# A three-layer compressed interaction network on one core: where SyncE issues the transfers of the symmetric pairs, and where ScalarE makes the second pair tile

## The chip, the cores and the metric

One core of a Trainium2 chip runs the whole kernel. The metric is device time in microseconds (us) of one execution, inputs and output in the chip's memory. Lower is better.

## What is computed

`r_x` has 2048 samples of 32 fields by 32 features. Each of three layers multiplies every row of its input h with every row of x, feature by feature, mixes the products with a weight matrix, adds a bias and applies relu:

```python
z = jnp.einsum('bhd,bmd,ohm->bod', h, x, W.reshape(O, H, F))
z = jax.nn.relu(z + b[None, :, None])
if i < n_layers - 1:
    half = O // 2
    h, direct = (z[:, :half, :], z[:, half:, :])
else:
    direct = z
```

Layer 0 has h = x (32 rows) and 128 outputs, layer 1 has 64 rows of h and 128 outputs, layer 2 has 64 rows and one output. The 64 + 64 + 1 direct outputs of a sample, summed over its 32 features, are the result (2048 x 129). All of it is in float32; the kernel splits the operands of layer 1 into a high and a low part.

## The kernel before, in words

**Tiling.** 16 samples by 32 features are a chunk of 512 columns; there are 128 chunks (`NC`), four of them (`BUFS`) make group i, and four groups make one g. Within a group k counts 0 to 3, and c = 4i + k. Every engine runs its own `step(g, s, k)` once per chunk in this order, and waits on semaphores for the others. The order is written out by hand.

**Layer 0** uses that products x_a x_b are symmetric. Distances 0 to 15 between a and b are 512 products of a chunk, made by VectorE (L690) from a copy of x in PSUM and rotated rows from DRAM, and multiplied by TensorE (L414, 8 records a chunk). Distance 16 has only 16 products a sample, so those of a whole group are made once: SyncE loads `xa` and `xb` for the next group with 8 transfers (`load_pairs`, L233), GpSimd multiplies them (`product16`, L337) in its step of k = 1, ahead of that chunk's other work, ScalarE rounds them into `pairA` (`round16`, L553, k = 1), GpSimd takes the remainder (`low16`, L342, behind its last operation of k = 1), and ScalarE builds a second tile `pairB` for the group's last two chunks with three copies (`second16`, L561 and L563). TensorE reads one of the tiles in one matmul a chunk (L422), the last of layer 0. The semaphores are `s_x16` (pairs landed), `s_p16` (product made), `s_b16` (second tile made) and `s_z0` (layer 0 of a chunk done).

**Layer 1** of a chunk is 2048 products in 16 tiles, in six units named P, R, Q, S, A, C. VectorE makes them (`mult`, L698, and `mult_dp`, L711), ScalarE rounds each unit to its high part (`cast`, L515, and `cast_dp`, L520), the low part is made by GpSimd for P, R, Q and S (`low`, L347: P and R of 2048 columns, Q and S of 1024) and by VectorE for A and C (`low_dp`, L716). TensorE takes three matmuls a tile (L441), 48 a chunk, in the order A, P, C, R, Q, S, and then layer 0 of chunk c + 2. Each unit has one buffer.

**From layer 0 to layer 1.** ScalarE's `out0` (L526) writes relu of layer 0 into `direct` and raises `s_r0`. SyncE then spreads h with three transfers into `hbs` (`spread_hb`, L226), ScalarE copies that to PSUM as hb (`copy_hb`, L542) and goes on to `cast("P", c)`; hb is one operand of the products R, S and C. In step c, SyncE waits for `out0` of chunk c + 1 and spreads it.

**SyncE's queue** issues nearly every transfer, one after another, and a wait holds up all that stands behind it. In step c before the change it issues: the spread of chunk c + 1 (L226), x for chunk c + 3 (L213, 4 transfers), rows of chunk c + 8 from the input to a scratch tensor in DRAM (L206, `copy_rows`), their repetition for chunk c + 7 (L209, `repeat_rows`), the upper rotated rows of chunk c + 2 (L221, 4), at k = 0 the 8 pair transfers of group i + 1 (L233), the lower rotated rows of chunk c + 4 (L217, 4), and at k = 3 four more of x for layer 2 (L237).

**Layer 2** takes two operations of TensorE a group (L452, in step k = 0 behind unit A) and once in four groups another (L458, k = 1).

Of the kernel before, what the change touches and what calls it, by code (L numbers as in the profile page):

```python
# [13 lines left out]
BUFS = 4  # L14
# [3 lines left out]
def cin_kernel(nc, r_x, W0, b0, W1, b1, W2, b2, out):  # L18
# [15 lines left out]
    NC = B // CB  # L34
    NS = NC // BUFS
# [17 lines left out]
    with ExitStack() as ctx:  # L53
# [75 lines left out]
        s_rows = sem("rows_written")  # L129
# [72 lines left out]
        @block.sync  # L202
        def _(sp):
            def copy_rows(c, half, done):
                dst = rows_of(c, F * half, F * half + F).rearrange("f (b d) -> f b d", d=D)
                sp.dma_start(dst, x_in[c:c + 1].rearrange("a f b d -> (a f) b d")).then_inc(done, 16)  # L206

            def repeat_rows(c):
                sp.dma_start(rows_of(c, F, 2 * F), rows_of(c, 0, F)).then_inc(s_rep, 16)  # L209

            def load_x4(c):
                for q in range(4):
                    sp.dma_start(x4[Q * q:Q * q + Q, :], rows_of(c, 0, F)).then_inc(s_x4, 16)  # L213

            def load_lo(c, k):
                for q in range(4):
                    sp.dma_start(xlo[Q * q:Q * q + Q, k, :, :], windows(c, q)).then_inc(s_xlo[k], 16)  # L217

            def load_hi(c, k):
                for q in range(4):  # L220
                    sp.dma_start(xhi[Q * q:Q * q + Q, k % 2, :, :], windows(c, 4 * T0 + q)).then_inc(s_xhi[k % 2], 16)  # L221

            def spread_hb(c, k):
                sp.wait_ge(s_r0, c + 1)
                for dst, src, rows in ((0, Q, Q), (Q, 0, H), (3 * Q, 0, Q)):
                    sp.dma_start(hbs[dst:dst + rows, :], direct[H + src:H + src + rows, k, :]).then_inc(s_hbs, 16)  # L226

            def load_pairs(g):
                for q, pair in enumerate((0, 0, 0, 1)):
                    for dst, row in ((xa, 0), (xb, G)):  # L230
                        c = BUFS * g + 2 * pair
                        src = xc[c:c + 2, row:row + G, :].rearrange("k i n -> i k n")
                        sp.dma_start(dst[Q * q:Q * q + Q, :], src).then_inc(s_x16, 16)  # L233

            def load_xq(i, s):
                for k in range(BUFS):
                    sp.dma_start(v[Q * k:Q * k + Q, s, :], rows_of(BUFS * i + k, 0, F)).then_inc(s_xq, 16)  # L237

            def store_z2(g):
                sp.wait_ge(s_z2s, g + 1)  # L240
                for s in range(SLABS):
                    sp.dma_start(z2rows[bass.ds(LOAD * g + BUFS * s, BUFS), :],
                                 z2s[Q * s:Q * s + BUFS, :]).then_inc(s_z2d, 16)

            def step(g, s, k):
                i = SLABS * g + s
                c = BUFS * i + k
                if 1 <= c < NC - 1:
                    spread_hb(c + 1, (k + 1) % BUFS)
                if c + 3 < NC:  # L250
                    sp.wait_ge(s_xps, c + 3)
                    load_x4(c + 3)
                if c + 7 < NC:
                    sp.wait_ge(s_rows, 16 * (c + 7 - BUFS) + 16)
                    if c + 8 < NC:
                        copy_rows(c + 8, 0, s_rows)
                    sp.wait_ge(s_rep, 16 * c + 48)
                    repeat_rows(c + 7)
                elif c + 7 == NC:
                    sp.wait_ge(s_rep, 16 * (NC - BUFS))  # L260
                if c + 2 < NC:
                    sp.wait_ge(s_p1["R"], c + 1)
                    load_hi(c + 2, k)
                if k == 0 and (i + 1 < NS):
                    sp.wait_ge(s_p16, i + 1)
                    load_pairs(i + 1)
                if c == 0:
                    sp.wait_ge(s_used["S"], 1)
                    sp.wait_ge(s_wl, 2)
                    load_lo(BUFS - 1, BUFS - 1)  # L270
                if c + BUFS < NC:
                    sp.wait_ge(s_p1["S"], c + 1)
                    sp.wait_ge(s_dp, 2 * c + 2)
                    sp.wait_ge(s_p1["Q"], c + 1)
                    load_lo(c + BUFS, k)
                if k == 3:
                    if g >= 1:
                        sp.wait_ge(s_z2s, g)
                    load_xq(i, s)
                if k == 3 and s == 0 and (i >= 1):  # L280
                    store_z2(g - 1)

            for half in range(2):
                copy_rows(0, half, s_first)
            for c in range(1, BUFS):
                copy_rows(c, 0, s_top)
            sp.wait_ge(s_first, 32)
            load_x4(0)
            load_lo(0, 0)
            sp.wait_ge(s_top, 16 * (BUFS - 1))  # L290
            load_pairs(0)
            for c in range(1, BUFS):
                copy_rows(c, 1, s_slab)
            load_hi(0, 0)
            sp.wait_ge(s_xps, 1)
            load_x4(1)
            sp.wait_ge(s_slab, 16 * (BUFS - 1))
            load_lo(1, 1)
            load_hi(1, 1)
            sp.wait_ge(s_xps, 2)  # L300
            load_x4(2)
            load_lo(2, 2)
            for c in range(BUFS, 2 * BUFS):
                copy_rows(c, 0, s_rows)
            sp.wait_ge(s_rows, 16 * BUFS)
            for c in range(BUFS, 2 * BUFS - 1):
                repeat_rows(c)
            chunks(step)
            last = LOAD * (NG - 1)
            sp.wait_ge(s_z2d, 16 * SLABS * (NG - 1))  # L310
            sp.dma_start(z2c[0:last, :], z2rows[0:last, :]).then_inc(s_z2c, 16)
            sp.wait_ge(s_z2s, NG)
            for s in range(SLABS):
                sp.dma_start(z2c[last + BUFS * s:last + BUFS * s + BUFS, :],
                             z2s[Q * s:Q * s + BUFS, :]).then_inc(s_z2c, 16)

            sp.wait_ge(s_otc, 5)
            sp.dma_start(out.rearrange("(p j) o -> p j o", j=CB), outT[:, :, :]).then_inc(s_out, 16)
            sp.wait_ge(s_out, 16)
# [185 lines left out]
        def _(act):  # L505
            def copy_x(c):
                act.wait_ge(s_x4, 64 * c + 64)
                if c >= 1:
                    act.wait_ge(s_p0, c)
                nc.scalar.copy(xps[:, :], x4[:, :]).then_inc(s_xps, 1)  # L510
# [44 lines left out]
            def second16(g, q):  # L555
                if q == 0:
                    act.wait_ge(s_l16, g + 1)
                    if g >= 1:
                        act.wait_ge(s_z0, g * BUFS)
                if q < 2:  # L560
                    nc.scalar.copy(pairB[Q * q:Q * q + Q, :], prod16[3 * Q:P, :])  # L561
                else:
                    nc.scalar.copy(pairB[3 * Q:P, :], pairA[3 * Q:P, :].bitcast(F32)).then_inc(s_b16, 1)  # L563
# [13 lines left out]
            def step(g, s, k):  # L577
                i = SLABS * g + s
                c = BUFS * i + k
                pairs = i + 1 < NS  # L580
                if c == 0:
                    out0(1, 1)
                    copy_ha(1, 1)
                    copy_x(2)
                    copy_hb(1)
                    for q in range(3):
                        second16(0, q)
                    return
                cast("P", c)
                cast_dp("A", c)  # L590
                cast("R", c)
                if k == 2 and s == 0 and (i >= 1):
                    out2(g - 1)
                out1(c - 1, (k - 1) % BUFS, i + (k - 1) // BUFS)
                if c + 1 < NC:
                    out0(c + 1, (k + 1) % BUFS)
                cast_dp("C", c)
                if k == 2 and pairs:
                    second16(i + 1, 0)
                if c + 2 < NC:  # L600
                    copy_x(c + 2)
                cast("Q", c)
                if c + 1 < NC:
                    copy_ha(c + 1, (k + 1) % BUFS)
                if k == 1 and pairs:
                    round16(i + 1)
                if k == 2 and pairs:
                    second16(i + 1, 1)
                cast("S", c)
                if k == 2 and pairs:  # L610
                    second16(i + 1, 2)
                if c + 1 < NC:
                    copy_hb(c + 1)

# [193 lines left out]
```

## Time and profile before

| what | value |
|---|---|
| median of 3 executions | 2174.18 us (2167.41 to 2180.2) |
| the profiled execution, its own time | 2178.8 us |
| its span | 2177.0 us |
| mean granted clock of TensorE | 0.962 |
| busy: PE, DVE, POOL, ACT | 92%, 86%, 85%, 74% |
| mean busy share of the DMA engines (their main queue) | 77.1% |

Of the profiled execution 1.8 us lie outside its span. PE is TensorE, DVE is VectorE, ACT is ScalarE, POOL is GpSimd, and SPq is SyncE's queue, whose instructions are DMA issues. A row of the timeline gives start, duration, engine, line, operation and tiles, and in square brackets how long the engine was idle ahead of it and on whom it waited. TensorE's records overlap, so their busy share says little; the distance between the starts of the same matmul in consecutive chunks says more. "Granted clock" is 1.00 at 2.4 GHz and 0.5 at 1.2 GHz.

### The profile page before, as it was taken

Reading aid. Unit: us, or ns where it says so; the run is one execution under the profiler, and the core shown is the slowest. Engines: PE = TensorE matmul, PEld = TensorE weight load, DVE = VectorE, ACT = ScalarE, POOL = GpSimd, SP = SyncE. Lnnn points to the kernel's source line nnn. Section 1 sums busy time; section 2 is a strip of 40 time slices with the busy share of each in tenths; the row PEclk is TensorE's granted clock in tenths of the full one; section 3 lists DMA queues with packets and bytes.
Section 4 is the critical chain, followed back from the end, with each engine's and each line's share of the span. In section 5 each row is a group of like instructions: output and inputs, shape, how many; then the busy total and the mean of one; then the engine's idle time right before and its main releaser. Section 6 shows DMA issues by size and latency. Waiting matters only on the chain.

```text
span 2177.0 us, 23773 instructions
## 1 busy us (share of the span) xinstructions
PE 2003.8 (92%) x7512; PEld 1415.5 (65%) x7512; DVE 1862.0 (86%) x1340; ACT 1613.2 (74%) x1811; POOL 1847.2 (85%) x584
## 2 busy tenths in 40 slices
PE   6899999999999999998999999999999999999997
PEld 2566676666676666766666666667666667666665
DVE  6788988888888889888899888898888898888986
ACT  4677777777877777777777777787777787777875
POOL 0888889888898888898888988889988889888896
PEclk9999999999999999999999999999999999999999
DMA  8877877778777878777787777877777977788871
GB/s 191 188 181 176 200 162 175 168 181 195 178 168 174 180 173 195 163 169 173 176 200 169 174 173 173 192 179 181 173 180 170 205 171 164 172 175 189 184 160 54
DMA packets 287870, 381.31 MB, mean 175 GB/s; under 512 B 109504, under 2 KB 109504, under 8 KB 287488
## 3 DMA queue, kind: packets, MB, share of 16 engines
q1 hardware_dynamic: 286832, 378.20, 77.1%
q10 hardware_dynamic: 912, 1.59, 0.2%
q8 instruction: 60, 0.98, 0.2%
q14 instruction: 66, 0.54, 0.1%
HBM read 345.53 MB, written 17.84 MB: 167 GB/s over the span
## 4 chain that ended last, share of the span: by engine, by line
PE 58%; SPq 16%; POOL 15%; DMA 5%; issue 3%; ACT 2%; DVE 1%; ACTq 0%; POOLq 0%; DVEq 0%
PE z L441 43%; PE z L414 14%; POOL prodl L347 13%; SPq L233 6%; DMA xb<-x_chunks 4%; SPq L213 3%; SPq L221 3%; SPq L226 2%; POOL prod L337 2%; SPq L206 1%; ACT direct L526 1%; PE z L422 1%; SPq L209 1%; POOL pairA L342 1%; PE uz L458 0%
## 5 line engine op out<-in xcount | busy, mean ns | idle before, releaser
L347 POOL TENSOR_TENSOR prodl<-prod,prodh 128x2048 fp32r<-128x2048 f32 x508 | 1763.2, 3508 | 45.0 <-ACT prodh L515 42.3
L441 PE MATMUL z<-prodh,w1Th 128*128 128x512 f32 x2032 | 831.4, 409 | 143.5 <-POOL prodl L347 140.5
L515 ACT CAST prodh<-prod 128x2048 fp32r<-128x2048 f32 x508 | 753.0, 1483 | 265.1 <-PE z L441 156.2
L441 PE MATMUL z<-prodl,w1Th 128*128 128x512 f32 x2032 | 814.7, 401 | 0.0
L441 PE MATMUL z<-prodh,w1Tl 128*128 128x512 f32 x2032 | 812.2, 400 | 0.0
L441 PEld LDWEIGHTS z<-prodh,w1Th 128*128 128x128 f32 x2032 | 396.1, 195 | 311.7 <-POOL prodl L347 170.8
L414 PE MATMUL z<-prod,w0T 128*128 128x512 f32 x1024 | 460.1, 592 | 1.5 <-DVE prod L690 1.5
L441 PEld LDWEIGHTS z<-prodh,w1Tl 128*128 128x128 f32 x2032 | 395.2, 194 | 87.4
L441 PEld LDWEIGHTS z<-prodl,w1Th 128*128 128x128 f32 x2032 | 396.6, 195 | 80.6
L716 DVE TENSOR_TENSOR prodl<-dp,prodh 128x1024 fp32r<-128x1024 f32 x254 | 309.6, 1219 | 135.3 <-ACT prodh L520 135.3
L414 PEld LDWEIGHTS z<-prod,w0T 128*128 128x128 f32 x1024 | 193.6, 189 | 196.7 <-issue 185.0
L698 DVE TENSOR_TENSOR prod<-hb,xhi 128x2048 f32<-128x2048 f32 x128 | 292.2, 2283 | 31.7 <-POOL prodl L347 31.0
L698 DVE TENSOR_TENSOR prod<-ha,xhi 128x2048 f32<-128x2048 f32 x128 | 292.2, 2283 | 28.8 <-POOL prodl L347 21.2
L690 DVE TENSOR_TENSOR prod<-xps,xlo 128x2048 f32<-128x2048 f32 x128 | 292.3, 2284 | 13.8 <-DMA xlo<-x_chunks 10.1
L337 POOL TENSOR_TENSOR prod<-xa,xb 128x512 f32<-128x512 f32 x32 | 41.1, 1286 | 265.3 <-DMA xb<-x_chunks 265.3
L520 ACT CAST prodh<-dp 128x1024 fp32r<-128x1024 f32 x254 | 255.6, 1006 | 0.3 <-DVE dp L711 0.3
L526 ACT ACTIVATE direct<-z,biases_and_qsel 128x512 f32<-128x512 f32 x128 | 88.2, 689 | 194.6 <-PE z L422 194.6
L698 DVE TENSOR_TENSOR prod<-hb,xlo 128x1024 f32<-128x1024 f32 x128 | 155.7, 1216 | 73.0 <-POOL prodl L347 73.0
L711 DVE TENSOR_TENSOR dp<-hb,xlo 128x1024 f32<-128x1024 f32 x127 | 156.5, 1233 | 4.4
L698 DVE TENSOR_TENSOR prod<-ha,xlo 128x1024 f32<-128x1024 f32 x128 | 155.5, 1215 | 0.0
L711 DVE TENSOR_TENSOR dp<-ha,xlo 128x1024 f32<-128x1024 f32 x127 | 155.3, 1223 | 0.0
L533 ACT COPY ha<-direct 64x512 f32<-64x512 f32 x256 | 149.5, 584 | 4.7
(75 smaller groups left out, 815.6 us busy)
## 6 DMA issues: line engine op xcount, KB each, us to landing
xlo<-x_chunks SPq DMA_DIRECT2D x512, 256.0 KB, 6.8
xhi<-x_chunks SPq DMA_DIRECT2D x512, 256.0 KB, 4.6
x<-x_chunks SPq DMA_DIRECT2D x512, 64.0 KB, 2.0
hbs<-direct SPq DMA_DIRECT2D x252, 64.0 KB, 2.8
hbs<-direct SPq DMA_DIRECT2D x126, 128.0 KB, 2.8
x_chunks<-in_r_x_dram SPq DMA_DIRECT2D x132, 64.0 KB, 2.4
xa<-x_chunks SPq DMA_DIRECT2D x128, 64.0 KB, 4.0
xb<-x_chunks SPq DMA_DIRECT2D x128, 64.0 KB, 3.6
```

The lines of the kernel that those rows point to most:

```text
L233: sp.dma_start(dst[Q * q:Q * q + Q, :], src).then_inc(s_x16, 16)
L347: nc.gpsimd.tensor_tensor(prodl[:, tiles(n), :], prod1[:, tiles(n), :], prodh[:, tiles(n), :].bitcast(F32), ALU.subtract).then_inc(s_lo[n], 1)
L414: nc.tensor.matmul(z0[:, :], w0T[:, t, :], prod0[:, t, :], start=(t == 0), stop=False)
L441: mm = nc.tensor.matmul(z1[:, :], w, p, start=first and t == FIRST[n] and m == 0, stop=last and t == FIRST[n] + COUNT[n] - 1 and m == len( ...
L515: nc.scalar.copy(prodh[:, tiles(n), :], prod1[:, tiles(n), :]).then_inc(s_hi[n], 1)
L520: nc.scalar.copy(prodh[:, tiles(n), :], dp[:, :, :]).then_inc(s_dh, 1)
L526: nc.scalar.activation(direct[:, k, :], z0[:, :], RELU, bias=b0s[:, :]).then_inc(s_r0, 1)
L533: last = nc.scalar.copy(h1[0][H * half:H * half + H, :], direct[H:O, k, :])
L690: nc.vector.tensor_tensor(prod0[:, :, :], xps[:, :].unsqueeze(1).broadcast_to([P, T0, C]), xlo[:, k, :, :], ALU.mult).then_inc(s_p0, 1)
L698: nc.vector.tensor_tensor(prod1[:, tiles(n), :], h1[SIDE[n]][:, :].unsqueeze(1).broadcast_to([P, COUNT[n], C]), x_of(n, k), ALU.mult).then ...
L711: nc.vector.tensor_tensor(product, h1[SIDE[n]][:, :].unsqueeze(1).broadcast_to([P, COUNT[n], C]), x_of(n, k), ALU.mult).then_inc(s_dp, 1)
L716: nc.vector.tensor_tensor(prodl[:, tiles(n), :], dp[:, :, :], prodh[:, tiles(n), :].bitcast(F32), ALU.subtract).then_inc(s_lo[n], 1)
```

## The change

```diff
--- before.py
+++ after.py
@@ -245,15 +245,19 @@
             def step(g, s, k):
                 i = SLABS * g + s
                 c = BUFS * i + k
+                if c + 7 < NC:
+                    sp.wait_ge(s_rows, 16 * (c + 7 - BUFS) + 16)
+                    if c + 8 < NC:
+                        copy_rows(c + 8, 0, s_rows)
+                if k == 0 and (i + 1 < NS):
+                    sp.wait_ge(s_p16, i + 1)
+                    load_pairs(i + 1)
                 if 1 <= c < NC - 1:
                     spread_hb(c + 1, (k + 1) % BUFS)
                 if c + 3 < NC:
                     sp.wait_ge(s_xps, c + 3)
                     load_x4(c + 3)
                 if c + 7 < NC:
-                    sp.wait_ge(s_rows, 16 * (c + 7 - BUFS) + 16)
-                    if c + 8 < NC:
-                        copy_rows(c + 8, 0, s_rows)
                     sp.wait_ge(s_rep, 16 * c + 48)
                     repeat_rows(c + 7)
                 elif c + 7 == NC:
@@ -261,9 +265,6 @@
                 if c + 2 < NC:
                     sp.wait_ge(s_p1["R"], c + 1)
                     load_hi(c + 2, k)
-                if k == 0 and (i + 1 < NS):
-                    sp.wait_ge(s_p16, i + 1)
-                    load_pairs(i + 1)
                 if c == 0:
                     sp.wait_ge(s_used["S"], 1)
                     sp.wait_ge(s_wl, 2)
@@ -595,20 +596,18 @@
                 if c + 1 < NC:
                     out0(c + 1, (k + 1) % BUFS)
                 cast_dp("C", c)
-                if k == 2 and pairs:
-                    second16(i + 1, 0)
                 if c + 2 < NC:
                     copy_x(c + 2)
+                if k == 0:
+                    second16(i, 2)
+                elif k >= 2 and pairs:
+                    second16(i + 1, k - 2)
                 cast("Q", c)
                 if c + 1 < NC:
                     copy_ha(c + 1, (k + 1) % BUFS)
                 if k == 1 and pairs:
                     round16(i + 1)
-                if k == 2 and pairs:
-                    second16(i + 1, 1)
                 cast("S", c)
-                if k == 2 and pairs:
-                    second16(i + 1, 2)
                 if c + 1 < NC:
                     copy_hb(c + 1)
 
```

SyncE's step now begins with the row copy (L206) and, at k = 0, the eight pair transfers, and only then waits for `s_r0` and spreads h. Nothing is added or removed on the queue. ScalarE's three copies into `pairB` stood in one step, k = 2; now the first stands in the step of k = 2, the second in that of k = 3, and the third in the step of k = 0 of the group that uses the tile, each between `copy_x` and the cast of Q. In the changed file the lines of ScalarE's helpers and of the other engines' are higher by one (L347 is L348), and from VectorE's on lower by one.

On SyncE, at the seam between k = 3 and k = 0 of a group, before (x is x4, v is the operand of layer 2, xa and xb are the pair tiles):

```order
L237 DMA v<-x_chunks 32x512 x3
L226 DMA hbs<-direct 32x512 [waits layer0_out_ready]
L226 DMA hbs<-direct 64x512
L226 DMA hbs<-direct 32x512
L213 DMA x<-x_chunks 32x512 [waits x_in_psum]
L213 DMA x<-x_chunks 32x512 x3
L206 DMA x_chunks<-in_r_x_dram 512x1x32 [waits rows_written]
L209 DMA x_chunks<-x_chunks 16x1024 [waits rows_repeated]
L221 DMA xhi<-x_chunks 32x4x512 [waits prod1_ready_R]
L221 DMA xhi<-x_chunks 32x4x512 x3
L233 DMA xa<-x_chunks 32x1x512 [waits prod16_ready]
```

and with the change:

```order
L237 DMA v<-x_chunks 32x512 x3
L206 DMA x_chunks<-in_r_x_dram 512x1x32 [waits rows_written]
L233 DMA xa<-x_chunks 32x1x512 [waits prod16_ready]
L233 DMA xb<-x_chunks 32x1x512
L233 DMA xa<-x_chunks 32x1x512
L233 DMA xb<-x_chunks 32x1x512
L233 DMA xa<-x_chunks 32x1x512
L233 DMA xb<-x_chunks 32x1x512
L233 DMA xa<-x_chunks 32x1x512
L233 DMA xb<-x_chunks 32x1x512
L226 DMA hbs<-direct 32x512 [waits layer0_out_ready]
L226 DMA hbs<-direct 64x512
```

The pair transfers stood behind 13 issues of their step and behind the wait for `out0` (layer0_out_ready); now they stand behind one issue and ahead of that wait.

On ScalarE, the step of k = 2 from `out0` to the copy of hb, before:

```order
L526 ACTIVATE direct<-z,biases_and_qsel 128x512 [waits sums_ready,z0_done]
L520 CAST prodh<-dp 128x1024 [waits unit_used_C,dp_ready]
L561 CAST pairB<-prod 32x512 [waits z0_done,pairA_ready]
L510 COPY xps<-x 128x512 [waits prod0_ready,x_in]
L515 CAST prodh<-prod 128x1024 [waits unit_used_Q,prod1_ready_Q]
L533 COPY ha<-direct 64x512 [waits prod1_ready_Q,layer0_out_ready]
L533 COPY ha<-direct 64x512
L561 CAST pairB<-prod 32x512
L515 CAST prodh<-prod 128x1024 [waits unit_used_S,prod1_ready_S]
L563 CAST pairB<-pairA 32x512
L542 COPY hb<-hbs 128x512 [waits hb_spread,dp_ready,prod1_ready_S]
```

and with the change:

```order
L527 ACTIVATE direct<-z,biases_and_qsel 128x512 [waits sums_ready,z0_done]
L521 CAST prodh<-dp 128x1024 [waits unit_used_C,dp_ready]
L511 COPY xps<-x 128x512 [waits prod0_ready,x_in]
L562 CAST pairB<-prod 32x512 [waits z0_done,pairA_ready]
L516 CAST prodh<-prod 128x1024 [waits unit_used_Q,prod1_ready_Q]
L534 COPY ha<-direct 64x512 [waits prod1_ready_Q,layer0_out_ready]
L534 COPY ha<-direct 64x512
L516 CAST prodh<-prod 128x1024 [waits unit_used_S,prod1_ready_S]
L543 COPY hb<-hbs 128x512 [waits hb_spread,dp_ready,prod1_ready_S]
```

One of the three copies is left in this step, behind the copy of x; the other two stand at the same place in the next two steps.

## Rows read from the trace of the kernel before

**Rows 1.** Waits of all engines: engine, line, releaser, us in total, times, longest.

```profile
POOL prod L337 <- DMA xb<-x_chunks: 265.3, 32, 35.5
PE z L441 <- POOL prodl L347: 140.5, 39, 9.7
POOL prodl L347 <- ACT prodh L515: 42.3, 75, 1.6
```

**Rows 2.** The chain that ended last, one group: start, duration, what.

```profile
1048.33 0.52 SPq L226
...
1055.53 0.56 SPq L233
...
1059.93 2.91 DMA xb<-x_chunks
...
1062.92 1.29 POOL prod L337
1064.21 4.50 POOL prodl L347
```

**Rows 3.** Timeline of TensorE in the same group: layer 0's last matmul, then the stall.

```profile
1046.78 0.79 PE L422 MATMUL z<-pairA,w16c 128*128 128x512 f32 x1
...
1062.58 0.79 PE L422 MATMUL z<-pairB,w16c 128*128 128x512 f32 x1
...
1068.76 0.50 PE L441 MATMUL z<-prodh,w1Th 128*128 128x512 f32 x1 [4.02 <-POOL prodl L347]
```

**Rows 4.** The chain one group earlier: layer 1 behind a stall, then undisturbed.

```profile
1001.99 12.60 PE z L441 x42
...
1018.24 10.97 PE z L441 x48
```

**Rows 5.** Stretch behind that stall: window, us, busy of five engines, clock, DMA.

```profile
1002.00:1008.00 6.00, 6.00 (x14) 4.79 (x15) 4.86 (x3) 0.60 (x2) 6.00 (x2) 0.51 0.99 226
```

**Rows 6.** Timeline of TensorE in the last group, which loads no pairs.

```profile
2123.93 0.79 PE L422 MATMUL z<-pairB,w16c 128*128 128x512 f32 x1
2138.48 0.79 PE L422 MATMUL z<-pairB,w16c 128*128 128x512 f32 x1
```

**Rows 7.** Timeline of GpSimd: the products of groups 1, 2 and 31.

```profile
60.15 1.26 POOL L337 TENSOR_TENSOR prod<-xa,xb 128x512 f32<-128x512 f32 x1 [35.54 <-DMA xb<-x_chunks]
125.80 1.30 POOL L337 TENSOR_TENSOR prod<-xa,xb 128x512 f32<-128x512 f32 x1 [6.74 <-DMA xb<-x_chunks]
2058.55 1.27 POOL L337 TENSOR_TENSOR prod<-xa,xb 128x512 f32<-128x512 f32 x1 [5.68 <-DMA xb<-x_chunks]
```

**Rows 8.** Timeline of SyncE's queue: first and last issues of k = 3.

```profile
1033.62 2.82 SPq L226 DMA_DIRECT2D hbs<-direct  x3
...
1043.73 1.82 SPq L237 DMA_DIRECT2D v<-x_chunks  x4
```

**Rows 9.** Transfers of L226: us from issue to landing.

```profile
DMA to landing us min/median/max: 1.9/2.8/6.9
```

**Rows 10.** Timeline of ScalarE: hb and unit P of chunk 4i + 1; a copy to pairB.

```profile
1019.90 0.62 ACT L561 CAST pairB<-prod 32x512 fp32r<-32x512 f32 x1
...
1053.73 0.59 ACT L542 COPY hb<-hbs 128x512 f32<-128x512 f32 x1 [0.78 <-DMA hbs<-direct]
1054.89 1.92 ACT L515 CAST prodh<-prod 128x2048 fp32r<-128x2048 f32 x1 [0.56 <-DVE prod L698]
```

**Rows 11.** Timeline of GpSimd: two chunks without a gap.

```profile
1028.29 27.79 POOL L347 TENSOR_TENSOR prodl<-prod,prodh 128x2048 fp32r<-128x2048 f32 x8 [0.78 <-ACT prodh L515]
```

**Rows 12.** Timeline of GpSimd around k = 1 of another group.

```profile
1462.46 13.84 POOL L347 TENSOR_TENSOR prodl<-prod,prodh 128x2048 fp32r<-128x2048 f32 x4
```

**Rows 13.** Timeline of TensorE in that group: unit S of k = 2, and layer 0.

```profile
1491.70 0.50 PE L441 MATMUL z<-prodh,w1Th 128*128 128x512 f32 x1 [0.34 <-POOL prodl L347]
...
1496.23 0.79 PE L422 MATMUL z<-pairA,w16c 128*128 128x512 f32 x1
```

**Rows 14.** Timeline of VectorE: the low part of C in k = 1.

```profile
1065.03 1.22 DVE L716 TENSOR_TENSOR prodl<-dp,prodh 128x1024 fp32r<-128x1024 f32 x1 [1.00 <-ACT prodh L520]
```

## The prediction

> **What bounds the kernel now.** I read the waits of all engines first. GpSimd sat 265.3 us idle ahead of the 32 pair products, waiting for the transfers of xb, and TensorE sat 140.5 us idle ahead of layer 1, waiting for GpSimd's low parts [rows 1]. The chain of waits ties the two together [rows 2]. In one group of four chunks it runs: layer 0 of chunk 4i + 1 ends, SyncE is released and spreads h (1048.33), issues x, rows and the upper rows, begins the pairs only at 1055.53, issues the last at 1059.3, which lands 2.91 later, at 1062.84; then GpSimd makes the product (1062.92) and low P (1064.21 to 1068.7), and TensorE goes on at 1068.76 after 4.02 us of idling [rows 3]. The next layer 0 that releases SyncE at k = 0 stands behind this, so it is a loop: one turn per group.
>
> The stall costs more than itself. In the six us behind one of them, after TensorE had idled, the granted clock is 0.51, that is 1.2 GHz [rows 5]; 42 matmuls of layer 1 then take 12.60 us, where 48 undisturbed ones take 10.97, so 42 would take 9.60 [rows 4]. That is 3.0 us lost per group, in those groups where the clock falls.
>
> **The pace without the stall.** The last group loads no pairs. There layer 0's last matmuls of two chunks lie 2138.48 - 2123.93 = 14.55 us apart [rows 6]. The step of k = 0 also holds layer 2 and takes 1062.58 - 1046.78 = 15.80 [rows 3]. A group at TensorE's pace is therefore 3 x 14.55 + 15.80 = 59.45 us. Today it is (2058.55 - 125.80) / 29 = 66.65 us between products [rows 7]. So 7.2 us a group are at stake.
>
> **Is GpSimd fast enough?** Two chunks take it 27.79 us without a gap [rows 11], four 55.6; the product of the pairs adds 1.29 [rows 2], their low part about as much, and the seams some 0.2. That is 58.4 us, 1.1 below TensorE's pace. It becomes nearly the next bound, so it matters when it can start low P of k = 1. In another group it began low P of k = 1 at 1462.46 and TensorE waited 0.34 us for low S of k = 2 at 1491.70, 29.24 later; layer 0's last matmul followed 4.53 after that [rows 12, 13]. In the group of rows 3, at pace, that last matmul would start at 1046.78 + 15.80 + 2 x 14.55 = 1091.68, so low S is wanted at 1087.15 and low P of k = 1 must begin by 1057.9. It now begins at 1064.21.
>
> **The change, part by part.**
>
> Pair transfers and the row copy ahead of the wait. SyncE ended k = 3 at 1043.73 + 1.82 = 1045.55 [rows 8] and then sat idle until 1048.33 [rows 2]. Now the row copy (one issue, 0.6) and 8 pairs at 0.63 (1059.93 - 1055.53 = 4.4 for 7, so 5.07) begin at 1045.55 and end at 1051.2, and the last lands 2.9 later, at 1054.1. GpSimd's low S of k = 0 ends at 1028.29 + 27.79 = 1056.08 [rows 11]. The pairs are there 2 us before it needs them, and the whole stall ahead of the product goes.
>
> What is moved past. The spread of h is issued at 1051.2 where it was 1048.33: 2.9 us later, pairs and row copy together less the 2.8 idle. The row copy of k = 3 also moves ahead of its own wait, which gives 0.6 back; and in this group the spread of k = 3 took 2.82 us [rows 8], where three issues of 0.6 take 1.8. So 1.3 to 2.3 us late is the rule. ScalarE copied hb at 1053.73, 0.78 after it could have, and cast unit P from 1054.89 to 1056.81 [rows 10]. Now hb is copied at 1055.0 to 1056.0, the cast ends 0.59 + 1.92 later, at 1057.6 to 1058.5. GpSimd's product ends at 1056.08 + 1.29 = 1057.4. Low P begins at 1057.6 to 1058.5 against a latest harmless start of 1057.9: a residual stall of 0 to 0.6 us. VectorE waits for the same hb for product R, up to 0.6 us later than now; it idles 1.00 us ahead of low C in that step [rows 14], which covers it. The x, repeat and upper-row transfers behind the spread start 1.3 to 2.3 us later, the lower rows some 3 us earlier; the upper rows of chunk 4i + 2 land near 1062 and are first read after 1065.03 [rows 14], so I cost them at nothing.
>
> Three copies in three steps. Each takes 0.62 us [rows 10] and ScalarE's work is unchanged. GpSimd's waits for casts are 42.3 us in all [rows 1], that is 1.3 a group, and this bounds the gain from above; today most of it is covered by GpSimd's longer wait. With that wait gone GpSimd's slack is about 1 us a group, so one copy ahead of the cast of S in k = 2 rather than two is worth 0 to 1 us. I count it inside the residual. The third copy now releases both GpSimd's next product and TensorE's matmul of chunk 4i + 2. It would run near 1051, 5 us before the former could start and 11 before the latter.
>
> **The sum**, against the profiled execution's own 2178.8 us. A group takes 59.45, plus 0.25 for layer 2's second part (about 1 us in one group of four), plus 0.45 of residual stalls: 60.15. 29 groups by 66.65 - 60.15 save 188.5 us. The period from 60.15 to 125.80 was 65.65 and saves 5.5. The first product, at 60.15 [rows 7], moves up by the x, repeat and upper-row issues that stood ahead of its pairs, some 4.6 us, of which I take 4. The last stall saves 4. Together 202 us, which gives 1977; the median of the runs shown lies 4.6 below the profiled one, so I say 1975.
>
> **A rule of the Trainium skill.** The spread's landing is the thin link: 1.9 to 6.9 us from issue, median 2.8 [rows 9]. The DMA engines are 0.99 busy in such stretches [rows 5]. The Trainium skill, DMA: Bandwidth & Descriptors, section Queues, rings and completion order, says that each engine takes the descriptors of one queue in the order of its ring. By that rule the spread would stand behind all eight pair transfers and the row copy, where before it stood ahead of them. No row of this trace shows that order. If the rule alone set the landing, the first rival's time would be the better forecast than mine.
>
> **The rivals.**
>
> 1. *The spread becomes the late one.* If it lands 2 us later than I carried over in each group, low P begins at about 1060 and TensorE stalls some 2 us a group without losing the clock: 31 x 1.6 more, about 2025. For it: the DMA share of 0.99, and eight transfers of 32 x 512 float32, 0.52 MB, put ahead of it. Against it: today it is issued behind the lower rows and layer 2's x, eight transfers too, and was copied 5.4 us after its first issue here (1048.33 to 1053.73) [rows 2, 10], which is what I carried over.
>
> 2. *The stall shrinks but the clock still falls.* If the spread lands at its maximum, 6.9 - 2.8 = 4.1 us late [rows 9], low P begins near 1062.5, TensorE stalls above 3 us and 3.0 us of slow clock are added [rows 4]. Low P is then 4.6 us past 1057.9 where it is 6.3 today; 1.7 saved in 31 groups is 53 us: about 2125.
>
> 3. *Slower.* The same link, past the tipping point: low P begins later than today's 1064.21 if hb is copied after 1064.21 - 1.92 - 0.59 = 1061.7, which is 8.0 us later than today. SyncE's issue can give 5.7 of it, when it has no idle time left ahead of the wait; the remaining 2.3 is the pairs' 0.52 MB at 226 GB/s [rows 5]. VectorE, which has no reserve beyond 1 us, would then be held too. At 2 us beyond that point, 31 x 2 gives about 2240. Against it: SyncE had 2.8 us idle here (1045.55 to 1048.33) [rows 2, 8], so its share is 2.9 and not 5.7.
>
> 4. *It does nothing.* If the pair product is held by something else at once (the third copy, say), the group stays at 66.6 and the time near 2174.
>
> **How the numbers follow.** Forecast 0.65 (1958 to 2000: residual 0 to 1.1 us a group, and the start-up's share), rival 1 0.19, rival 2 0.09, rival 3 0.04, rival 4 0.03. The range from 1956 to 2045 holds the first two. About 0.5% is what a measurement can tell from no change; faster 0.93, the same 0.03, slower 0.04.
>
> **What would show it.** GpSimd's wait for xb near zero instead of 265.3 us; groups of about 60 us between products; TensorE's waits for GpSimd below 30 us, many of 0.1 to 0.5 us; a mean granted clock of 0.99 or more; SyncE's share gone from the chain. ScalarE's wait for hbs grows above today's, to 30 to 80 us. I am wrong if the product is on time and the group still takes over 62 us, if hb arrives more than 3 us later than today, or if the granted clock stays at 0.96.

## The result and the profile after

The changed kernel takes 1974.75 us (median of four, 1974.38 to 1975.83) against 2174.7 us before, a ratio of 0.9083 with a 95% interval of 0.9056 to 0.911. The forecast was 1975. Its profiled execution took 1974.96 us, 203.8 less than that of before; the prediction's sum for it was 202 and 1977. The sum came close, but not term by term, as the points below show.

First four of the waits in the changed kernel, in the form of [rows 1]: engine, line, releaser, us in total, times, longest.

```profile
POOL prodl L348 <- ACT prodh L516: 52.0, 93, 5.2
POOL prod L338 <- DMA xb<-x_chunks: 45.1, 2, 27.9
ACT hb L543 <- DMA hbs<-direct: 44.1, 30, 11.0
PE z L442 <- POOL prodl L348: 2.4, 2, 2.1
```

GpSimd waits for the pairs only twice, both at the start; the 30 later waits, of 5.7 to 8.3 us, are gone. TensorE waits 2.4 us for GpSimd where it waited 140.5. What grew is ScalarE's wait for the spread, from 18.8 us to 44.1: that is the price.

The page's busy times, then the chain's shares by engine:

```profile
PE 1933.9 (98%) x7512; PEld 1381.4 (70%) x7512; DVE 1857.7 (94%) x1340; ACT 1615.2 (82%) x1811; POOL 1851.7 (94%) x584
...
PE 89%; POOL 3%; SPq 3%; DMA 1%; ACT 1%; issue 1%; DVE 1%; ACTq 0%; DVEq 0%; POOLq 0%
```

SyncE's queue has 3% of the chain, where it had 16%. The mean granted clock is 0.993, where it was 0.962.

One group in detail. The timeline of TensorE, layer 0's last matmul in four chunks running, as [rows 3]:

```profile
1066.62 0.79 PE L423 MATMUL z<-pairA,w16c 128*128 128x512 f32 x1
...
1082.41 0.79 PE L423 MATMUL z<-pairB,w16c 128*128 128x512 f32 x1
...
1096.96 0.79 PE L423 MATMUL z<-pairB,w16c 128*128 128x512 f32 x1
...
1111.88 0.79 PE L423 MATMUL z<-pairA,w16c 128*128 128x512 f32 x1
```

The distances are 15.79, 14.55 and 14.92 us. The first two are the stall-free pace of [rows 3, 6]; only the third holds a residual, of 0.37 us. In 21 of 29 groups that residual is at most 0.05. Now SyncE's queue in the same group, as [rows 8]:

```profile
1062.30 1.82 SPq L237 DMA_DIRECT2D v<-x_chunks  x4
1064.17 1.33 SPq L242 DMA_DIRECT2D z_rows<-z2s  x4
1065.55 0.59 SPq L206 DMA_DIRECT2D x_chunks<-in_r_x_dram  x1
1066.17 0.63 SPq L233 DMA_DIRECT2D xa<-x_chunks  x1
...
1071.42 0.59 SPq L233 DMA_DIRECT2D xb<-x_chunks  x1
1072.06 1.87 SPq L226 DMA_DIRECT2D hbs<-direct  x3
```

This is one of the late groups, since four stores of layer 2 stand there as well: the spread is issued 5.4 us after the matmul at 1066.62 (median of the groups 3.5, before 1.55). ScalarE's hb and GpSimd's product and low P follow, as [rows 10, 12]:

```profile
1075.48 0.59 ACT L543 COPY hb<-hbs 128x512 f32<-128x512 f32 x1 [1.95 <-DMA hbs<-direct]
1076.01 1.91 ACT L516 CAST prodh<-prod 128x2048 fp32r<-128x2048 f32 x1
```

```profile
1076.06 1.36 POOL L338 TENSOR_TENSOR prod<-xa,xb 128x512 f32<-128x512 f32 x1
1077.99 13.93 POOL L348 TENSOR_TENSOR prodl<-prod,prodh 128x2048 fp32r<-128x2048 f32 x4 [0.57 <-ACT prodh L516]
```

The product now starts the moment GpSimd is free. Low P begins 0.57 us later than it could, because of the cast that stands behind hb: the link that the prediction called thin, at 1077.99 - 1066.62 = 11.37 us against a harmless 11.1.

From one kernel to another the fairest measure is the distance from layer 0's last matmul of chunk 4i + 1 to the other events of k = 0 and 1. The table has the means over 30 groups, taken from the timelines; "cost" is the median time less 1974.75, divided by 31 groups.

| kernel | spread issued | hb copied | low P begins | clock | median us | cost a group |
|---|---|---|---|---|---|---|
| before | 1.55 | 6.57 | 17.66 | 0.962 | 2174.7 | 6.45 |
| changed | 3.71 | 7.97 | 10.86 | 0.993 | 1974.75 | 0 |
| e1 | 3.60 | 7.94 | 10.76 | 0.995 | 1981.74 | 0.23 |
| e2 | 1.55 | 6.98 | 17.64 | 0.961 | 2170.96 | 6.33 |
| e3 | 1.55 | 6.94 | 11.69 | 0.993 | 1995.68 | 0.68 |
| e4 | 3.82 | 8.74 | 11.30 | 0.994 | 1982.13 | 0.24 |
| e5 | 5.99 | 12.81 | 15.31 | 0.976 | 2110.44 | 4.38 |
| e6 | 7.99 | 17.50 | 19.99 | 0.942 | 2266.88 | 9.42 |
| e12 | 1.55, by ScalarE | 9.06 | 12.81 | 0.997 | 2019.3 | 1.44 |

For e3 to e6 and e12, and for the kernel before, the cost is close to low P's start less 11.1: 0.6, 0.2, 4.2, 8.9, 1.7 and 6.6 by that rule. The clock lost behind a stall does not come on top: the kernel before, at 0.962, costs 6.45 us a group for a low P that is 6.6 us late. The rule does not say on whom TensorE waited. In the kernel before it was low P; in e5 and e6 it was another operation that follows the same late hb, as shown below, so these two do not show low P as the cause by itself.

### The profile page after: what moved, and what is told of

It is laid out like the page before. It is cut to its first block, busy times and chain, and to the rows that moved or that the text cites. A ratio compares the mean times of both kernels' runs of the same rounds, so it can differ in the third digit from the quotient of the medians.

```text
span 1973.2 us, 23773 instructions
## 1 busy us (share of the span) xinstructions
PE 1933.9 (98%) x7512; PEld 1381.4 (70%) x7512; DVE 1857.7 (94%) x1340; ACT 1615.2 (82%) x1811; POOL 1851.7 (94%) x584
## 4 chain that ended last, share of the span: by engine, by line
PE 89%; POOL 3%; SPq 3%; DMA 1%; ACT 1%; issue 1%; DVE 1%; ACTq 0%; DVEq 0%; POOLq 0%
PE z L442 65%; PE z L415 21%; POOL prodl L348 3%; PE uz L453 1%; PE z L423 1%; SPq L233 1%; DMA hbs<-direct 1%; ACT prodh L516 0%; SPq L217 0%; SPq L226 0%; PE uz L459 0%; SPq L213 0%; DMA x_chunks<-in_r_x_dram 0%; SPq L221 0%; POOL pairA L343 0%
## 5 line engine op out<-in xcount | busy, mean ns | idle before, releaser
L348 POOL TENSOR_TENSOR prodl<-prod,prodh 128x2048 fp32r<-128x2048 f32 x508 | 1768.2, 3516 | 56.3 <-ACT prodh L516 52.0
L442 PE MATMUL z<-prodh,w1Th 128*128 128x512 f32 x2032 | 798.9, 393 | 9.8 <-ACT direct L572 7.3
L442 PE MATMUL z<-prodl,w1Th 128*128 128x512 f32 x2032 | 793.1, 390 | 0.0
L442 PE MATMUL z<-prodh,w1Tl 128*128 128x512 f32 x2032 | 792.7, 390 | 0.0
L442 PEld LDWEIGHTS z<-prodh,w1Th 128*128 128x128 f32 x2032 | 382.7, 188 | 151.2 <-issue 41.8
L442 PEld LDWEIGHTS z<-prodh,w1Tl 128*128 128x128 f32 x2032 | 382.5, 188 | 81.2
L442 PEld LDWEIGHTS z<-prodl,w1Th 128*128 128x128 f32 x2032 | 382.4, 188 | 78.0
L543 ACT COPY hb<-hbs 128x512 f32<-128x512 f32 x126 | 74.5, 591 | 46.9 <-DMA hbs<-direct 44.1
```

What stands on the lines that cost most here:

```text
L348: nc.gpsimd.tensor_tensor(prodl[:, tiles(n), :], prod1[:, tiles(n), :], prodh[:, tiles(n), :].bitcast(F32), ALU.subtract).then_inc(s_lo[n], 1)
L442: mm = nc.tensor.matmul(z1[:, :], w, p, start=first and t == FIRST[n] and m == 0, stop=last and t == FIRST[n] + COUNT[n] - 1 and m == len( ...
L543: nc.scalar.copy(h1[1][:, :], hbs[:, :]).then_inc(s_hb, 1)
```

## The experiments

### Which part of the change it was

**e1, SyncE's part alone**; ScalarE as before.

```diff
+                if k == 2 and pairs:
+                    second16(i + 1, 0)
                 if c + 2 < NC:
                     copy_x(c + 2)
-                if k == 0:
-                    second16(i, 2)
-                elif k >= 2 and pairs:
-                    second16(i + 1, k - 2)
...
+                if k == 2 and pairs:
+                    second16(i + 1, 1)
...
+                if k == 2 and pairs:
+                    second16(i + 1, 2)
```

> SyncE's part alone: the three copies into the second pair tile stay in the step of k = 2. Theory (the loop through SyncE was the whole cost): 1975 to 1985, GpSimd's wait for xb gone; at k = 2 the cast of S is 0.62 us later, GpSimd has about 1 us of reserve a group, so the group grows by 0 to 0.3 us. Rival (spreading the three copies is what lets TensorE keep its pace): each group loses 0.6 to 1.2 us, 1995 to 2012.

It took 1981.74 us (1980.27 to 1983.0), ratio 0.9098 (0.9084 to 0.9112). So SyncE's part is 193 of the 200 us. ScalarE's part adds 7, and the runs of the two kernels do not overlap, though the intervals of their ratios do. The traces agree on a small gain: low P begins no later than in the changed kernel, but the two last chunks of a group take 14.64 and 14.71 us (medians) where they take 14.59 and 14.55 there.

**e2, ScalarE's part alone**; SyncE as before. Against the changed kernel, SyncE's chunk loses its new head:

```diff
-                if c + 7 < NC:
-                    sp.wait_ge(s_rows, 16 * (c + 7 - BUFS) + 16)
-                    if c + 8 < NC:
-                        copy_rows(c + 8, 0, s_rows)
-                if k == 0 and (i + 1 < NS):
-                    sp.wait_ge(s_p16, i + 1)
-                    load_pairs(i + 1)
                 if 1 <= c < NC - 1:
                     spread_hb(c + 1, (k + 1) % BUFS)
...
                 if c + 7 < NC:
+                    sp.wait_ge(s_rows, 16 * (c + 7 - BUFS) + 16)
+                    if c + 8 < NC:
+                        copy_rows(c + 8, 0, s_rows)
...
                     load_hi(c + 2, k)
+                if k == 0 and (i + 1 < NS):
+                    sp.wait_ge(s_p16, i + 1)
+                    load_pairs(i + 1)
```

> ScalarE's part alone: SyncE's order is that of before. Theory: GpSimd's waits for casts at k = 2 (0.40 + 0.51 + 0.78 us in one group) shrink, but low P of k = 1 is set by the pair transfers, so the period stays at 66.6: 2165 to 2180. Rival (the casts bound the group): 1.0 to 1.7 us a group less, 2120 to 2145.

2170.96 us (2168.32 to 2174.43), ratio 0.9972 (0.9956 to 0.9989). Low P begins at 17.64, as before. The first wait of its list is still the pairs':

```profile
POOL prod L337 <- DMA xb<-x_chunks: 258.7, 32, 34.6
```

With the loop through SyncE in place, ScalarE's reserve of a group is worth 0.3%.

**e4, the row copy stays where it was**; only the pairs move.

```diff
                 if c + 7 < NC:
                     sp.wait_ge(s_rows, 16 * (c + 7 - BUFS) + 16)
-                    if c + 8 < NC:
-                        copy_rows(c + 8, 0, s_rows)
                 if k == 0 and (i + 1 < NS):
...
                 if c + 7 < NC:
+                    if c + 8 < NC:
+                        copy_rows(c + 8, 0, s_rows)
                     sp.wait_ge(s_rep, 16 * c + 48)
```

> The row copy (L206) stays behind the transfers of x, only the pairs move ahead of the spread. Theory: the copy is one issue of 0.6 us that nobody waits for soon, so 1973 to 1978; the spread at k = 0 is issued 0.6 us sooner. Rival (the copy's place matters, since the repetition for the next chunks waits for it): 1980 to 1995.

1982.13 us (1981.85 to 1982.26), ratio 0.91 (0.9087 to 0.9114): 7.4 us slower than the changed kernel, with no overlap of their runs but one of their intervals. The expected 1973 to 1978 missed; the time lies in the range of the rival named there, whose reason was another. The spread is issued at nearly the same time (3.82 against 3.71) but hb is copied 0.77 us later. One group's copy, in e4:

```profile
178.52 0.59 ACT L543 COPY hb<-hbs 128x512 f32<-128x512 f32 x1 [2.70 <-DMA hbs<-direct]
```

The same group in the changed kernel:

```profile
176.74 0.59 ACT L543 COPY hb<-hbs 128x512 f32<-128x512 f32 x1 [0.86 <-DMA hbs<-direct]
```

Both spreads were issued within 0.1 us of each other (172.86 and 172.80). In e4 the row copy stands among the transfers released by `out0`, so the 2 MB of upper and lower rows behind it were issued 1.4 and 0.7 us later (161.91 and 164.04 against 160.55 and 163.32), and their backlog was that much longer when the spread came. On average the lower rows of k = 3 landed 4.2 us after layer 0's last matmul, against 3.3, and the spread 8.6 against 7.8. That explanation was read from two traces, not tried by itself.

### What one microsecond of a late low P costs

**e3, the pairs directly behind the spread.**

```diff
-                if k == 0 and (i + 1 < NS):
-                    sp.wait_ge(s_p16, i + 1)
-                    load_pairs(i + 1)
                 if 1 <= c < NC - 1:
                     spread_hb(c + 1, (k + 1) % BUFS)
+                if k == 0 and (i + 1 < NS):
+                    sp.wait_ge(s_p16, i + 1)
+                    load_pairs(i + 1)
```

> The pair transfers directly behind the spread of h instead of ahead of it; everything else as changed. They are issued 3.4 to 8.4 us after layer 0's last matmul starts and land at 11.3 to 13.2; low P of k = 1 then begins 12.6 to 14.5 after it, where 11.1 does no harm. Theory (one us of late low P is one us a group): 1.5 to 3.4 us a group, 2020 to 2080, granted clock still 0.98 or more unless the stall passes 3 us. Rival (only the wait for out0 matters, the place behind it does not): 1975.

1995.68 us (1991.67 to 1997.18), ratio 0.916 (0.9143 to 0.9176). The time was below the expected 2020 to 2080, since the pairs landed sooner than assumed: 2.3 us after their issue (median of xa) where the changed kernel has 4.8. Low P began at 11.69, and a group cost 0.68 us against 0.6 by the rule. So most of the gain is in putting the pairs ahead of the issues of x, repeat and upper rows; going ahead of the wait itself is worth the last 21 us.

### Is the spread the thin link, and what delays it?

**e5 and e6** put more transfers ahead of the spread at k = 0: the upper rows (1 MB), then the lower rows as well (2 MB). The edit of e5; e6 adds `load_lo` with its waits in the same place:

```diff
+                if k == 0 and c >= 1:
+                    sp.wait_ge(s_p1["R"], c + 1)
+                    load_hi(c + 2, k)
                 if 1 <= c < NC - 1:
                     spread_hb(c + 1, (k + 1) % BUFS)
...
-                if c + 2 < NC:
+                if c + 2 < NC and (k > 0 or c == 0):
```

> At k = 0 the four transfers of the upper rows (1 MB) also go ahead of the spread of h. Their issue takes 2.1 us. Theory of issue (the spread lands some 4 us after its first issue, wherever it stands): hb is copied 10.1 us after layer 0's last matmul instead of 8.0, low P of k = 1 begins at 12.8 where 11.1 does no harm, 1.7 us a group: about 2025. Theory of the queue (the spread lands only when what stands ahead of it has drained, as the rule of ring order says; 1 MB at 220 GB/s is 4.7 us): hb at 12.5 to 13, low P at 15 to 15.5, 4 us a group and the clock falls in most groups (0.97): 2090 to 2130.

> At k = 0 the upper and the lower rows (2 MB, 3.9 us of issue) go ahead of the spread. Theory of issue: hb at 12, low P at 14.8, 3.7 us a group, the clock begins to fall: 2090 to 2120. Theory of the queue: hb at 16 to 17.5, low P later than the 17.7 of the kernel before, the third rival of the prediction comes true: slower than before, 2190 to 2260.

e5 took 2110.44 us (0.9706, interval 0.968 to 0.9731), e6 2266.88 us (1.0425, interval 1.0398 to 1.0452). In e5 hb, low P and the time fell where the theory of the queue put them. In e6 hb and low P did, and the time came out 7 us above its 2190 to 2260. In e5 three issues of the spread begin at 1081.39:

```profile
1079.34 2.00 SPq L221 DMA_DIRECT2D xhi<-x_chunks  x4
1081.39 1.80 SPq L226 DMA_DIRECT2D hbs<-direct  x3
```

and ScalarE gets it 6.2 us later:

```profile
1087.64 0.59 ACT L546 COPY hb<-hbs 128x512 f32<-128x512 f32 x1 [5.07 <-DMA hbs<-direct]
```

In e6 it is issued at 1091.49 and copied at 1100.60, 9.1 us later:

```profile
1091.49 1.81 SPq L226 DMA_DIRECT2D hbs<-direct  x3
...
1100.60 0.59 ACT L551 COPY hb<-hbs 128x512 f32<-128x512 f32 x1 [9.73 <-DMA hbs<-direct]
```

Against the changed kernel the issue moved by 2.3 and 4.3 us on average, and the copy of hb by 4.8 and 9.5: over half of each delay is backlog. The 1.05 and 2.10 MB put ahead, divided by 4.84 and 9.53 us, are 217 and 220 GB/s, about what the DMA engines move in a busy stretch [rows 5]. e6 is the prediction's third rival made real: slower than before, with low P at 19.99 us where the kernel before has 17.66. Its waits show which engines were held, the first of them GpSimd and VectorE, as forecast, and TensorE by a path that was not:

```profile
POOL prodl L356 <- ACT prodh L524: 344.0, 118, 10.6
ACT hb L551 <- DMA hbs<-direct: 331.7, 32, 12.0
DVE prod L705 <- ACT hb L551: 265.6, 32, 10.2
...
PE z L450 <- ACT direct L580: 228.9, 33, 8.7
```

TensorE waits 228.9 us for `out1` (L580), which frees layer 1's accumulator. `out1` stands on ScalarE behind the copy of hb and three casts, so a late spread stops TensorE there before GpSimd's low part does. It is the same in e5: 88.5 us for `out1`, 7.7 for low parts.

**e12, the spread on another queue.** As e5, but at k = 0 ScalarE issues the spread itself, on its own DMA queue, behind `out0`, and SyncE no longer does. The edit on ScalarE:

```diff
                 if c + 1 < NC:
                     out0(c + 1, (k + 1) % BUFS)
+                if k == 0:
+                    spread_hb(c + 1, (k + 1) % BUFS)
                 cast_dp("C", c)
```

> As e5 (upper rows ahead at k = 0 on SyncE), but the spread of chunk 4i + 1 is issued by ScalarE, on its own DMA queue, right behind out0. Theory of the ring (a transfer waits for what stands ahead of it in its own queue): the spread passes the backlog, lands 2 to 3 us after its issue, hb is copied at 8 to 9 us after layer 0's last matmul; ScalarE pays 1.8 us of issue at k = 0: 1975 to 2000. Theory of the engines (the 16 DMA engines are full, whichever queue asks): hb at 12 or later as in e5, 2090 to 2130.

2019.3 us (2018.97 to 2019.62), ratio 0.9288. The transfers by issuing queue, with KB each and median us to landing:

```profile
hbs<-direct SPq DMA_DIRECT2D x190, 64.0 KB, 2.0
hbs<-direct SPq DMA_DIRECT2D x95, 128.0 KB, 2.3
hbs<-direct ACTq DMA_DIRECT2D x62, 64.0 KB, 4.7
hbs<-direct ACTq DMA_DIRECT2D x31, 128.0 KB, 4.6
```

The last two rows are the spreads of k = 0. hb was copied at 9.06 us where e5 has 12.81. That is close to the 8 to 9 of the theory of the ring, but it does not show the theory. Its landing of 2 to 3 us was missed, at 4.7. And ScalarE issued the spread early: its three issues begin 1.55 to 2.8 us after layer 0's last matmul, where SyncE's first issue of the upper rows comes at 3.6 on average. In one group they begin when ScalarE's three issues, which start at 1091.39, are over:

```profile
1094.19 1.20 SPq L221 DMA_DIRECT2D xhi<-x_chunks  x1
```

So the 1 MB was issued behind the spread and stood ahead of it on neither theory, and e12 leaves open whether a spread on another queue would pass it. Beside the pairs, its own queue gave no early landing either: 7.9 us after the matmul, where the kernel before, issuing at the same 1.55, has 6.3. ScalarE did not even wait for it (0.2 us in the whole run); hb was copied as soon as ScalarE was free:

```profile
1098.84 0.59 ACT L551 COPY hb<-hbs 128x512 f32<-128x512 f32 x1
```

The time is above the expected 2000 because three issues on ScalarE held it for 1.9 us:

```profile
1091.39 1.81 ACTq L535 DMA_DIRECT2D hbs<-direct  x3
1093.29 1.02 ACT L524 CAST prodh<-dp 128x1024 fp32r<-128x1024 f32 x1 [1.94 <-issue]
```

The casts of Q and S behind it were late, and GpSimd reached the product at 11.56 instead of 9.45, with the pairs there since 7.8. So low P began at 12.81 for want of GpSimd, not of hb.

### What bounds the changed kernel

**e7, a third of layer 1's matmuls left out** (those with the low part of the weights, so the output misses that correction).

```diff
-                    passes = ((w1Th[:, t, :], prodh[:, t, :]), (w1Th[:, t, :], prodl[:, t, :]),
-                              (w1Tl[:, t, :], prodh[:, t, :]))
+                    passes = ((w1Th[:, t, :], prodh[:, t, :]), (w1Th[:, t, :], prodl[:, t, :]))
```

> Leaves out the third of TensorE's three matmuls per tile of layer 1 (low part of the weights), 16 of 48 a chunk, 3.65 us. A group of TensorE is then 44.9 us. Theory (GpSimd is 1.1 us a group behind TensorE, VectorE about as close): a group takes 58.4 to 59.2 instead of 59.8, 1935 to 1957. Rival (TensorE's work is the whole bound, with room on the others): 1500 to 1650.

1936.59 us, ratio 0.8906. Taking 14.6 us of work a group from TensorE gave 38.2 us in all, 1.2 a group. TensorE now waits for GpSimd:

```profile
PE z L441 <- POOL prodl L348: 232.4, 299, 2.3
```

The prediction had put GpSimd 1.1 us a group below TensorE's pace, and that is what was there: a group took 58.60 us between products, where the prediction had 58.4 for GpSimd. The changed kernel is bound by TensorE, and 2% below it lies the next bound.

### The start

**e9, e11, e13.** In the changed kernel's first chunks the spread of chunk 2 was issued at 60.82 and copied at 71.88, behind 2 MB of lower rows. e9 moves the lower rows of chunk 3 ahead of x and holds those of chunk 4 until the spread is out; e11 leaves x first; e13 adds to e11 that six of the eight pair transfers are issued at k = 2 of the group before.

```diff
+                if c == 0:
+                    sp.wait_ge(s_used["S"], 1)
+                    sp.wait_ge(s_wl, 2)
+                    load_lo(BUFS - 1, BUFS - 1)
                 if 1 <= c < NC - 1:
                     spread_hb(c + 1, (k + 1) % BUFS)
+                if c == 1:
+                    load_lo(BUFS, 0)
...
-                if c == 0:
-                    sp.wait_ge(s_used["S"], 1)
-                    sp.wait_ge(s_wl, 2)
-                    load_lo(BUFS - 1, BUFS - 1)
-                if c + BUFS < NC:
+                if 1 <= c < NC - BUFS:
```

e11 against e9:

```diff
-                if c == 0:
-                    sp.wait_ge(s_used["S"], 1)
-                    sp.wait_ge(s_wl, 2)
-                    load_lo(BUFS - 1, BUFS - 1)
...
                     load_x4(c + 3)
+                if c == 0:
+                    sp.wait_ge(s_used["S"], 1)
+                    sp.wait_ge(s_wl, 2)
+                    load_lo(BUFS - 1, BUFS - 1)
```

e13 against e11, where `load_pairs` also takes the part of the group to load:

```diff
+                if k == 2 and (i + 2 < NS):
+                    sp.wait_ge(s_p16, i + 2)
+                    load_pairs(i + 2, 0)
                 if k == 0 and (i + 1 < NS):
                     sp.wait_ge(s_p16, i + 1)
-                    load_pairs(i + 1)
+                    load_pairs(i + 1, 1 if i else None)
```

> Only the start: in the first chunk the lower rows of chunk 3 are loaded ahead of x for chunk 3, and those of chunk 4 wait until the spread of chunk 2 is issued. In the changed kernel that spread lands 9.5 us after its issue, behind 2 MB of lower rows, and VectorE waits 8.3 us for chunk 3's. Theory of the queue: the spread lands 6 to 8 us sooner, VectorE's wait falls to 2 to 4 us, 4 to 7 us in all: 1968 to 1971. Rival (the start is bound by GpSimd's four low parts, which begin at 54 either way): 1973 to 1975.

> The start as in e9, but x for chunk 3 ahead of the lower rows of chunk 3: in e9 ScalarE waited 5.4 us for x. Only the lower rows of chunk 4 are held back behind the spread. If x was the late one: VectorE's layer 0 of chunk 3 begins 1 to 3 us sooner than in e9 (61.9), 1966 to 1969. If GpSimd's low parts are the bound of the start by now: the same as e9, 1968 to 1971.

> e11 and, besides, six of the eight pair transfers of the next group already at k = 2 of the group before, two at k = 0. The spread at k = 0 is then issued at once (1.5 us after layer 0's last matmul instead of 3.5). What residual stall there is in the changed kernel is 0.1 to 0.2 us a group, so this gains 2 to 5 us on e11 at most: 1962 to 1967. Rival (the six transfers at k = 2 make that chunk's spread late, where GpSimd has least reserve): 1970 to 1985.

They took 1969.23 (1968.53 to 1973.07), 1970.18 (1968.78 to 1970.76) and 1969.84 us (1969.62 to 1972.26), ratios 0.9057 (0.9041 to 0.9073), 0.9061 (0.9044 to 0.9079) and 0.9061 (0.9043 to 0.9078). In e9 the copy of that spread came at 67.28, 6.7 us after its issue at 60.61, and so 4.6 us sooner, not the expected 6 to 8:

```profile
67.28 0.59 ACT L545 COPY hb<-hbs 128x512 f32<-128x512 f32 x1 [1.70 <-DMA hbs<-direct]
```

All three lie 5 us below the changed kernel and their runs don't overlap with its runs, though they were timed on other occasions and the intervals of the ratios overlap. The gain stands in the start: layer 0's last matmul of chunk 5 begins at 109.45 in the changed kernel, at 104.23 in e9, 104.52 in e11 and 106.21 in e13, and the groups behind take the same 59.8 to 59.9 us. In e11 VectorE's layer 0 of chunk 3 began no sooner than in e9 (62.62 against 61.94), since it now waited 3.9 us for the lower rows where it had waited 4.5 for x; the late x was not what held it. They are the fastest complete kernels here. e13 brings the spread back to 1.55 us and hb to 7.0, and is not faster than e11: low P begins at 10.73, already harmless, so nothing was left to gain there. Its expected 1962 to 1967 missed for that reason.

## Why the prediction was right, and where it was off

**The loop as forecast, the residual too large.** The product waits for nothing from the second group on, and a group takes (1854.24 - 118.89) / 29 = 59.84 us between the products of groups 2 and 31:

```profile
52.83 1.28 POOL L338 TENSOR_TENSOR prod<-xa,xb 128x512 f32<-128x512 f32 x1 [27.91 <-DMA xb<-x_chunks]
...
118.89 1.32 POOL L338 TENSOR_TENSOR prod<-xa,xb 128x512 f32<-128x512 f32 x1
...
1854.24 1.31 POOL L338 TENSOR_TENSOR prod<-xa,xb 128x512 f32<-128x512 f32 x1
```

The prediction said 60.15: 59.45 of pace, 0.25 for layer 2's second part and 0.45 of stalls. The second part is 1.24 us in seven of these groups, 0.30; the stalls are the rest, 0.09. The residual was sized five times too large: 29 groups saved 197.5 us where the sum had 188.5.

**The start and the end: mis-sized.** The first product came 7.3 us sooner (4 forecast). The next period was 118.89 - 52.83 = 66.06 us and saved nothing (5.5 forecast): GpSimd waited 5.19 us there for a cast behind the spread that landed late. And from the last product to the end it took 118.96 us against 118.45, so the 4 us for the last stall were counted twice: in the kernel before that product was itself late, and its delay is in the periods already. 7.3 - 0.4 + 197.5 - 0.5 is 203.9; the spans differ by 203.8. A residual too large (9.0 us) and a first product too cautious (3.3) were cancelled by the second period (5.9) and the double count (4.5), which is why 1975 says less of the method than it seems to. The last step was luck too: the sum gave 1977 for the profiled execution, and with the whole 4.6 us by which the median lay below the profiled execution of before it would have been 1972. The prediction took 2 of them without a reason, and in the changed kernel the two differ by 0.2.

**The thin link: as forecast.** The spread is issued 2.2 us later and hb copied 1.4 us later on average (1.3 to 2.3 forecast), low P begins at 10.86 on average, where the forecast's 1057.6 to 1058.5 means 10.8 to 11.7, and the harmless limit of 11.1 that was worked out from rows of before fits the costs of e3 to e6 and e12 within 0.6 us a group.

**The row copy: wrong.** It was priced as one issue that gives 0.6 us back. Left in its place, it costs 7.4 us (e4), by the landing of the spread and not by its issue.

**ScalarE's copies: in range.** 0 to 1 us a group was said; it is 0.23 (e1), a difference of two medians.

**The rule of the Trainium skill.** In e5 and e6, with 1 and 2 MB more ahead of the spread, hb could be copied only 6.2 and 9.1 us after the spread's first issue. The prediction had weighed, against its landing of 2.8 us, what the Trainium skill, DMA: Bandwidth & Descriptors, section Queues, rings and completion order, states: each DMA engine takes the descriptors of one queue in the order of its ring. These two landings agree with it, but they would look the same if the engines served whatever was issued first, from any queue, and e12 does not separate the two. Why the first rival did not come about is argued, not tried: the backlog at the spread's turn was short. On average the lower rows had landed 3.3 us after the matmul and layer 2's x at 4.3, and the spread is first issued at 3.7. The eight pair transfers ahead of it are issued at 64 KB in 0.63 us, about 100 GB/s, and the engines moved 226 in the busy stretch of [rows 5].

**The rivals.** The second, a clock that still falls, did not come: e5 shows it, 0.976 with a low P at 15.31. The third needs hb 8.0 us later than in the kernel before; e6 made it 10.9 later and was 4.3% slower. The fourth did not come: the group is at 59.84, not 66.6.

What stays open: whether e4's 7.4 us is the order of issue alone, whether the three starts differ from one another, and whether bytes ahead of the spread delay it only when they stand in its own queue.

## What to carry to other kernels

A transfer for the next round whose buffer is free belongs ahead of the wait that its queue sits in, and what it pushes back must be priced by landing, the bytes still to be moved ahead of it over the bandwidth, not by issue alone. Work out the latest harmless start of the first operation behind it from a stretch where the engines run at pace; here every microsecond past that point cost about one microsecond a round, from 0.2 to 9. Count a round's saving from event to event once, and then ask whether the event at the end is itself the late one.

## What the runs showed of the hardware

Three small transfers landed 2.5 us after issue (median) in the changed kernel, yet 9.5 us behind 2 MB in its start. The same three from ScalarE's queue landed in 4.7 us beside SyncE's pair transfers, and their issue held ScalarE's arithmetic for 1.94 us. The row copy's own landing went from 2.4 to 7.7 us when it moved behind the lower rows (at k = 0 behind layer 2's x as well):

```profile
x_chunks<-in_r_x_dram SPq DMA_DIRECT2D x132, 64.0 KB, 7.7
```

SyncE waits 9.4 us in all for row copies, in three waits, where it waited 8.8 in the kernel before, so the later landing cost next to nothing.
